# Local attention: GpSimd's multiplication of q and k by their norms behind the preceding tile's scaled probabilities, and the rotation table behind that

### What does this kernel compute?

```python
h = shift_token(x)
q, k, v = split(h @ wqkv)                 # 8 heads of 64
q, k = l2norm(q) * qs, l2norm(k) * ksc
q, k = rotary_xpos(q, k)                  # q*cos*scale + rotate_half(q)*sin*scale
o = local_attention(q, k, v)              # windows of 128 that see the window before them
x = x + o @ wo
```

### Which lines change?

The table is made at the end of GpSimd's step and no longer at its start, still for tile t+1. The multiplication by the norms waits until all eight heads' probabilities of the preceding tile are scaled. For the first tile of a layer there is no such wait.

```diff
             def step(pair, odd):
                 cur, last = (tile_at(pair, before, odd, -k) for k in (0, 1))
-                if exists(pair, odd, 1):
-                    if not exists(pair, odd, 0):
-                        pool.wait_ge(sem.w_attn_in, m.w_attn_count(before))
+                if not exists(pair, odd, 0):
+                    pool.wait_ge(sem.w_attn_in, m.w_attn_count(before))
                     scale_tables(pair, odd, 1)
-                if not exists(pair, odd, 0):
                     return
...
                 pool.wait_ge(sem.rnorm_made, cur.count + 1)
                 pool.wait_ge(sem.qk_joined, cur.count + 1)
+                if exists(pair, odd, -1):
+                    pass_gate(pool, sem, sem.probs_normal, WH * last.count + WH)
                 nc.gpsimd.tensor_tensor(qk[:]...,
                                         rnorm[:, cur.slot]..., ALU.mult).then_inc(sem.qk_rotated, 1)
+                if exists(pair, odd, 1):
+                    scale_tables(pair, odd, 1)
```

### Where does the old version spend its time?

The page is one execution under the profiler, slowest core; times in us unless marked ns, Lnnn a source line. Parts: engine busy times, 40 slices in busy tenths (PEclk is TensorE's granted clock), DMA queues, the critical chain, the costliest instruction groups (busy, mean ns, idle before and its releaser), DMA issues. The chain is left out here.

```text
span 4825.3 us, 102322 instructions
## 1 busy us (share of the span) xinstructions
PE 4276.6 (89%) x32768; PEld 2827.3 (59%) x32768; DVE 3781.4 (78%) x9022; ACT 2700.6 (56%) x5206; POOL 1357.0 (28%) x1285
## 2 busy tenths in 40 slices
PE   5998898997987499989989999998799979899897
PEld 4887777886864133333333333333588868688676
DVE  6999558997658598969878798984799955799855
ACT  5666335665323166757656676766366633566632
POOL 5666006664025000000000000001566610566500
PEclk9999999999999599979999899999899999999999
DMA  2001100001016302020220202001100110000102
GB/s 78 20 20 33 36 19 22 20 20 50 21 55 176 55 3 29 2 29 2 28 26 5 28 2 28 2 2 35 57 20 20 36 35 15 25 20 20 43 27 78
DMA packets 178538, 149.61 MB, mean 31 GB/s; under 512 B 22320, under 2 KB 173456, under 8 KB 176528
## 3 DMA queue, kind: packets, MB, share of 16 engines
q1 hardware_dynamic: 136144, 120.78, 10.7%
q10 hardware_dynamic: 42112, 25.17, 1.8%
HBM read 82.45 MB, written 29.88 MB: 23 GB/s over the span
## 5 line engine op out<-in xcount | busy, mean ns | idle before, releaser
L1233 ACT ACTIVATE d_probs<-d_st 128x1024 f32<-128x1024 f32 (+3 forms) x1152 | 1089.3, 956 | 564.0 <-PE d_st L1169 278.8
L1271 DVE TENSOR_REDUCE d_chunk_max<-d_s 128x1 f32<-128x512 f32 x1792 | 1150.2, 686 | 159.8 <-PE d_s L1133 150.2
L1133 PE MATMUL d_s<-d_k,d_q 48*128 48x512 f32 (+3 forms) x2304 | 590.6, 509 | 162.1 <-DVE d_chunk_max L1271 62.8
L1188 PE MATMUL d_o<-d_probs,d_v 128*32 128x256 f32 (+1 forms) x8704 | 725.3, 400 | 4.6 <-ACT d_sums L1227 1.9
L1133 PEld LDWEIGHTS d_s<-d_k,d_q 48*128 48x128 f32 x2304 | 228.6, 194 | 670.0 <-DVE d_chunk_max L1271 458.4
L323 ACT ACTIVATE probs_s<-scores_s,lowest_s 128x256 f32<-128x256 f32 x1024 | 508.2, 499 | 147.1 <-DVE lowest_s L365 147.1
L383 DVE TENSOR_SCALAR probs_s<-probs_s,rsum_s 128x256 f32<-128x256 f32 x1024 | 528.2, 577 | 9.0
L1164 PE MATMUL d_st<-d_q,d_k 50*128 50x512 f32 (+3 forms) x2304 | 465.2, 399 | 0.4 <-ACT d_probs L1233 0.4
L1314 POOL CAST d_max_parts<-d_neg_max 128x8 fp32r<-128x8 f32 x64 | 12.2, 191 | 1595.8 <-DVE d_neg_max L1276 1545.2
L365 DVE CUSTOM_DVE_ANT_0 scores_s<-ring_s,masks 128x256 f32<-128x256 f32 x1024 | 363.4, 420 | 124.2 <-PE ring_s L247 124.2
L439 POOL TENSOR_TENSOR rnorm_s<-ssq_s,minus_half 128x16 f32<-128x16 f32 x128 | 374.7, 2927 | 10.7
(11 more groups left out here) (150 smaller groups left out, 8667.9 us busy)
## 6 DMA issues: line engine op xcount, KB each, us to landing
rope_raw_s<-in_rope_dram SPq DMA_DIRECT2D x128, 128.0 KB, 3.4
parts_dram<-c_partsT ACTq DMA_DIRECT2D x32, 512.0 KB, 3.5
d_q<-parts_dram SPq DMA_DIRECT2D x42, 256.0 KB, 11.4
d_k<-parts_dram SPq DMA_DIRECT2D x42, 256.0 KB, 16.1
h_s<-tokens SPq DMA_DIRECT2D x128, 64.0 KB
mlp_h_s<-tokens SPq DMA_DIRECT2D x32, 256.0 KB
h_s<-tokens SPq DMA_DIRECT2D x128, 63.5 KB
mlp_h_s<-tokens SPq DMA_DIRECT2D x32, 254.0 KB
```

The source lines that it names most:

```text
L1133: nc.tensor.matmul(s_ps[:, (n + head) % BANKS, 0:w], q[rows(head, SROWS), b, t * P:(t + 1) * P], k[rows(head, SROWS), b, c * GW:c * GW + w ...
L1188: mm = nc.tensor.matmul(o_ps[32 * c:32 * c + 32, cols], vh[:, b, head, j0 + odd], probs[:, n % PROBS, head, cols], start=(j0 == 0 and half ...
L1233: nc.scalar.activation(probs[:, n % PROBS, :, col:GW], st[:, n % 2, :, col:GW], ACT.Exp).then_inc(exp_made, 1)
L1271: nc.vector.tensor_reduce(largest, s, AX.X, ALU.max).then_inc(s_read, 1)
```

### How long did it take before?

| | before |
|---|---|
| median of three runs | 4815.47 us |
| profiled execution, its own time | 4827.11 us |
| its span in the trace | 4825.3 us |
| TensorE busy | 4276.6 us (89%) |
| VectorE busy | 3781.4 us (78%) |
| ScalarE busy | 2700.6 us (56%) |
| GpSimd busy | 1357.0 us (28%) |
| 200 to 400 us, local attention: TensorE, VectorE, GpSimd busy | 191.54, 186.13, 124.46 us of 200 |
| in the same stretch, granted clock | 1.00 |
| L393 starts of two neighbouring tiles | 306.26 and 319.68 us |
| VectorE's idle time ahead of a tile's scores (L365) | 0.86 us |

### What was expected?

VectorE was taken to set the pace at 13.42 us a tile. Adding 3.0 and removing 1.83 us a tile over 124 gated tiles gave 4815 + 150 = 4965 us, 8 in 10 between 4920 and 5020 us.

### Did it help?

The kernel now needs 3.2% more time.

The changed kernel takes 4972.73 us in the median of four runs (4964.47 to 4997.37), the kernel before, with a run beside it, 4820.43 us. The ratio is 1.0317, with a 95% interval of 1.0287 to 1.0348: slower by 3.2%.

What follows compares the result with a forecast made beforehand.

Steps and rivals of the forecast that it cites:

- The gain per tile: VectorE's scalings (L383): GpSimd's overlap costs them 1.83 us a tile, and all of it comes off.
- The added stretch: Between VectorE's scalings and L393: passing to GpSimd, L442, L419 and back add 3.0 us a tile, all on VectorE's chain.
- The sum: Whole kernel: about 1.2 us a tile added over 124 gated tiles, 150 us, giving 4965 us.
- the case in which the kernel would have become faster: At L393: hardly any wait for the table, 1.83 us a tile stays as gain, 4588 us; faster by over 0.3%: 4%.

### Why was the prediction right, and where a step was not?

**The main cause.** The change puts two GpSimd instructions in a row between VectorE's last scaling of the probabilities and the rotation (L393) that VectorE does next. VectorE has nothing else to do in that time. It waits 2.86 or 2.96 us there in each of 120 tiles, about 349 us in all, and its whole idle time ahead of the rotation grows by 358.2 us, while the scalings, no longer overlapped by GpSimd, give back only 223.7 us. Measured: 4972.73 us, 1.0317 times the time before.

**The gain per tile.** The prediction said that GpSimd's norm multiplication and table cost the scalings 1.83 us a tile by their overlap and that all of it would go. The busy time of the scalings fell by 223.7 us, which is 1.80 us in each of the 124 tiles with a gate.

**The added stretch.** It was put together from rows: 0.25 us from VectorE to GpSimd, 1.86 for the norm multiplication, 0.79 for the table, 0.1 back, 3.0 in all. Measured in a tile: 0.18, 1.86, 0.72, 0.10, which is 2.86. Over the 120 tiles with this stretch the wait was 2.91 us. That this wait stands wholly on the chain was right as well: VectorE's wait for scores stayed at 124 us, and a tile takes 14.49 to 14.60 us instead of 13.42.

**The sum.** 1.2 us a tile in 124 tiles was predicted, 150 us in all, 4965 us. The medians differ by 152 us, the spans of the two profiled executions by 137.3 us, and the measured terms add up to 358.2 - 223.7 = 134.5 us. That the medians come within 2 us of the forecast is closer than the parts bear out, and so partly luck. One part was miscounted: the gate stands in 31 tiles of each of the four layers, but a layer's second rotation takes a table with no gate ahead of it, so the added stretch stands in 120 tiles and not in 124. In those four the rotation waits 7.34 to 7.39 us for the table, where before it waited 3.10 to 5.58 us for ScalarE's squares.

**What it left out.** The prediction had no term for TensorE's clock. None was needed, since the granted clock stayed at 1.00 from 200 to 400 us, but nothing in the prediction says why it would, so this is luck. With the table multiplied twice, which is 0.8 us more of waiting a tile, the clock fell in most tiles, and the kernel took 252 us more than the changed one, where the wait alone comes to 100.

**That it takes both halves together.** With the gate alone (the norm multiplication waits, the table is made a tile ahead as before) the kernel took 4781.15 us, 0.992 of before (0.9889 to 0.9952). With the late table alone it took 4834.95 us, 1.0013 of before (0.9985 to 1.004), since in the tile looked at the table was ready 1.85 us ahead of its use. With both it is 1.0317. With the table late and only the table waiting for the scalings, the norm multiplication running freely, it took 4934.28 us, 1.0222 of before.

**The step that failed** is the price of the case in which the kernel would have become faster. The prediction said that if the rotation hardly waited for the table, the 1.83 us a tile would stay as gain, 4588 us. The gate alone is that case: the rotation didn't wait for the table, and only 0.8% was won. TensorE was left out of that step. Before the change it was busy 191.54 of 200 us; with the gate alone it sets the pace (196.67 of 200 us busy, 13.03 us a tile, where the prediction's gain would have needed 11.6), and VectorE's wait for scores grows from 124.2 to 269.1 us. The forecast itself didn't hang on this, because the change moved the kernel away from TensorE's limit.

**Why VectorE is stretched at all.** Before the change a scaling that began under the norm multiplication took 1.75 us instead of 0.35, and ended 0.14 us after it; one that began under the table took 0.83 us and ended 0.15 us after it. The Trainium skill, "SBUF — State Buffer", section "Who interferes with whom", describes this as one engine holding a port pair for its whole instruction; the trace agrees, though it shows only the times and not the ports. With the gate, none of these long scalings was left in the tiles looked at.

### What carries over to other kernels?

Ending a collision by making one engine wait is paid on the chain of whatever stands behind the wait: before adding the gate, list everything that follows it in that engine's order, and move ahead of it what the other engine needs next. Here the same gate is worth 0.8% with the table ahead of it and costs 3.2% with the table behind it. And price a gain by the next limit: of 224 us taken off VectorE only 45 us were left (4826.53 - 4781.15), because TensorE, busy 191.54 of 200 us, was 4% from its own.

### What did the runs show of the hardware?

Longer waits went with a lower clock of TensorE. With the table multiplied twice the waits ahead of its transposes of the probabilities were 2.06 and 2.17 us in two neighbouring tiles, instead of 1.25 to 1.36, and in the tile shown the granted clock was 0.50 (1.2 GHz) from 305.7 to 307.5 us and 1.00 again from 308.8 us. The scores' matmuls took 3.11 us instead of 2.00, VectorE's wait for them 148.6 us more in all, and the mean granted clock from 200 to 400 us was 0.91, where the changed kernel has 1.00. So 0.8 us more of waiting a tile cost 2 us a tile. The Trainium skill, "TensorE: Matmul & The Clock Gate", section "HAM oscillation — how this bites in real kernels", tells of matmul groups that each start at the lower clock after TensorE has waited about 3 to 5 us for a DMA. The trace agrees in kind and not in length: no wait in the tile shown was over 2.17 us. It was seen in most tiles, not in every one: the next tile, with a wait of 2.06 us, kept the full clock. Why the one fell and the other did not stays open.
